# Output projection of the third layer: which PSUM bank each of its four row tiles accumulates in

**Profile.** The page is one execution under the profiler, slowest core; times in us unless marked ns, Lnnn a source line. Parts: engine busy times, 40 slices in busy tenths (PEclk is TensorE's granted clock), DMA queues, the critical chain, the costliest instruction groups (busy, mean ns, idle before and its releaser), DMA issues. The chain is left out here.

```text
span 2914.6 us, 59573 instructions
## 1 busy us (share of the span) xinstructions
PE 2759.4 (95%) x23360; PEld 2363.3 (81%) x23360; DVE 2121.5 (73%) x4962; ACT 1138.3 (39%) x2241; POOL 1379.1 (47%) x1255
## 2 busy tenths in 40 slices
PE   8999999999959999999999959999999999999997
PEld 7888999888848888888888847888888888788776
DVE  5788888888847676676677657778777876667765
ACT  2344444434422322232223214444444444554554
POOL 6755765576537555565555534222222223333333
PEclk9999999999979999999999979999999999999998
DMA  5011211121041111011011021111111111111111
GB/s 149 29 51 51 65 61 50 53 65 58 30 125 32 37 52 29 24 52 30 27 48 36 18 72 54 35 38 48 48 48 32 41 48 48 59 54 56 48 60 46
DMA packets 135015, 146.06 MB, mean 50 GB/s; under 512 B 57296, under 2 KB 132688, under 8 KB 134736
## 3 DMA queue, kind: packets, MB, share of 16 engines
q1 hardware_dynamic: 134736, 142.25, 15.9%
HBM read 91.89 MB, written 50.33 MB: 49 GB/s over the span
## 5 line engine op out<-in xcount | busy, mean ns | idle before, releaser
L1135 DVE TENSOR_TENSOR l_val<-l_ring,l_vec 64x384 f32<-64x384 f32 x512 | 284.5, 556 | 76.0 <-PE l_ring L950 69.0
L950 PE MATMUL l_ring<-whi,l_hhi 128*128 128x384 f32 x1152 | 272.7, 345 | 5.8 <-POOL wlo L79 5.8
L1858 POOL TENSOR_TENSOR h_proba<-h_proba,h_mx 128x512 f32<-128x512 f32 x96 | 100.6, 1048 | 349.3 <-DVE h_mx L1717 349.3
L950 PE MATMUL l_ring<-whi,l_hlo 128*128 128x384 f32 x1152 | 263.8, 337 | 0.0
L950 PE MATMUL l_ring<-wlo,l_hhi 128*128 128x384 f32 x1152 | 263.7, 337 | 0.0
L1466 PE MATMUL h_ring<-h_hhi,whi 128*128 128x512 f32 x576 | 241.8, 420 | 17.6 <-ACT h_q L1614 15.2
L1858 POOL TENSOR_TENSOR h_probb<-h_probb,h_mx 128x512 f32<-128x512 f32 x96 | 100.2, 1043 | 324.0 <-DVE h_mx L1717 324.0
L680 POOL TENSOR_TENSOR l_hlo<-l_hf,l_hhi 128x512 fp32r<-128x512 f32 x96 | 128.5, 1364 | 255.5 <-DVE l_hhi L477 255.5
L445 ACT ACTIVATE l_mt<-l_ring 128x512 f32<-128x512 f32 x192 | 114.8, 598 | 292.6 <-PE l_ring L345 292.6
L1466 PE MATMUL h_ring<-h_hlo,whi 128*128 128x512 f32 x576 | 228.4, 396 | 0.0
L1466 PE MATMUL h_ring<-h_hhi,wlo 128*128 128x512 f32 x576 | 228.2, 396 | 0.0
(11 more groups left out here) (213 smaller groups left out, 6720.6 us busy)
## 6 DMA issues: line engine op xcount, KB each, us to landing
l_hf<-xt SPq DMA_DIRECT2D x16, 864.0 KB, 5.2
l_x<-x SPq DMA_DIRECT2D x16, 768.0 KB, 4.5
h_xa<-x SPq DMA_DIRECT2D x32, 384.0 KB, 4.5
h_xb<-x SPq DMA_DIRECT2D x32, 384.0 KB, 5.1
x<-l_zfa SPq DMA_DIRECT2D x8, 768.0 KB, 3.5
x<-l_zfb SPq DMA_DIRECT2D x8, 768.0 KB, 4.3
l_xa<-x SPq DMA_DIRECT2D x16, 384.0 KB, 3.1
l_xb<-x SPq DMA_DIRECT2D x16, 384.0 KB, 3.3
```

The costliest lines, as they stand in the source:

```text
L950: mm = nc.tensor.matmul(ring[k % RING][:, 0:D], hh[:, c, first:first + P], ww[:, c, :], start=(j == 0), stop=(j == len(terms) - 1))
L1135: ins = nc.vector.tensor_tensor(val[half, (g + b) % GRAPHS, 0:D], ring[k % RING][half, 0:D], bias[half, :], ALU.add)
L1858: nc.gpsimd.tensor_tensor(row, row, mx[:, c, ts, :].rearrange("p t h -> p (t h)").unsqueeze(2) .broadcast_to([P, 2 * HP, S]), ALU.subtract ...
```

**Starting point.**

- time, median of 3: 2915.94 us (2915.21 to 2917.95)
- the profiled execution: its time / its span: 2916.61 us / 2914.6 us
- mean granted TensorE clock: 0.985
- TensorE matmul busy: 2759.4 us (95%)
- VectorE busy: 2121.5 us (73%)
- ScalarE busy: 1138.3 us (39%)
- GpSimd busy: 1379.1 us (47%)
- query and key matmuls, L1466 (`hhi` by `whi`, one of three forms): 241.8 us busy, 576 of them, mean 420 ns

**Reference program.**

```python
def _L2_gnn_ref(x, encoding_bias, Wq, Wk, Wv, bv, Wo, bo):      # the third of four layers
    q = (x @ Wq.T).reshape(B, N, 12, 32)                         # k, v alike (v + bv)
    a = einsum('bnhd,bmhd->bhnm', q, k) * SCALE + encoding_bias[:, None, :, :]
    ...
    o = einsum('bhnm,bmhd->bnhd', softmax(a), v).reshape(B, N, 384)
    return o @ Wo.T + bo                                         # the output projection
...
x = _layernorm(x + _L2_gnn_ref(x, adj, ...), axis=-1)            # x: 128 graphs x 64 rows x 384, f32
```

**Patch.** Row tiles 0 to 3 of `result` accumulated in `ring[0]`, `ring[1]`, `ring[0]`, `ring[1]`; now they accumulate in `ring[0]`, `ring[1]`, `ot[1]`, `ring[0]`. The waits follow: tile 2 waits for the low part of tile 3 (the last read of `ot[1]`), tile 3 for `result_out` 0, the first query projection after it for `result_out` 3 (before: `result_out` 2), the first key projection for `result_out` 1 (before: `result_out` 3), and `output` of tile 1, which writes `ot[1]`, for `result_out` 2.

```diff
         output_banks = (pt[0], pt[1], ot[0], ot[1])
+        result_banks = (ring[0], ring[1], ot[1], ring[0])
...
             def query_key(n, k):
...
                 elif project(n - 2):
-                    pe.wait_ge(w_evac, T * (n - 2) + 3 + k)
+                    pe.wait_ge(w_evac, T * (n - 2) + (4, 2)[k])
...
             def output(n, t):
...
                 if t == 1 and project(n - 1):
-                    pe.wait_ge(olo_done, T * n)
+                    pe.wait_ge(w_evac, T * (n - 1) + 3)
...
             def result(n, t):
                 pe.wait_ge(olo_done, T * n + t + 1)
                 if t < 2:
                     pe.wait_ge(v_evac, T * (n + 1) + 3 + t)
+                elif t == 2:
+                    pe.wait_ge(olo_done, T * (n + 1))
                 else:
-                    pe.wait_ge(w_evac, T * n + t - 1)
-                row_major(lambda c: ohi[:, t, c, :], lambda c: olo[:, t, c, :], weight(n, 3), ring[t % 2][:, 0:D])\
+                    pe.wait_ge(w_evac, T * n + 1)
+                row_major(lambda c: ohi[:, t, c, :], lambda c: olo[:, t, c, :], weight(n, 3), result_banks[t][:, 0:D])\
                     .then_inc(w_done, 1)
...
             def result_out(n, t):
                 dve.wait_ge(x_used, 2 * n + 2)
                 dve.wait_ge(w_done, T * n + t + 1)
-                nc.vector.tensor_tensor(z[n % 2][:, t, :], ring[t % 2][:, 0:D], z[n % 2][:, t, :], ALU.add)\
+                nc.vector.tensor_tensor(z[n % 2][:, t, :], result_banks[t][:, 0:D], z[n % 2][:, t, :], ALU.add)\
                     .then_inc(w_evac, 1)
```

**Forecast.** The prediction took TensorE's chain of waits from tile 3 on to move the whole slot: 1.48 us won less 0.84 given back leaves 0.64 us a slot, 10.2 us by 16 slots, giving 2906 us, range 2901 to 2912.

**Effect.** The edit hardly moved the run time (-0.36%).

| | before | with the change |
|---|---|---|
| time, median of 5 | 2917.36 us (2915.21 to 2918.47) | 2906.51 us (2905.52 to 2907.01) |
| ratio, 95% interval | | 0.9964 [0.9952, 0.9976] |
| the profiled execution's span | 2914.6 us | 2903.9 us |
| mean granted TensorE clock | 0.985 | 0.985 |
| TensorE matmul busy | 2759.4 us | 2755.8 us |

The kernel is 10.85 us faster, and the clock is the same. The lines of `kernel.py` moved by 1 to 3: the output projection is L1475 after the change, the query and key projections L1467, the copies L1770.

What follows compares the result with a forecast made beforehand.

Steps and rivals of the forecast that it cites:

- the gain comes from the waits and not from the banks: Output projection, tiles 2 and 3: removing TensorE's two waits gives the gain; new banks with old waits would take about 2933 us.
- the copy of tile 1 (the second of the four, 0 to 3) would not move: VectorE's copies of the output projection: copy 1 stays where it is, reached only after the maxima, at 2081.26.
- the query projection would start 0.64 us earlier in each slot: First query projection after the output projection: 0.64 us a slot is left, by 16 slots 10.2 us.
- 1.48 us won: Output projection: tile 2's late start of 0.87 us and tile 3's of 0.61 us both disappear in each slot.
- 0.84 us given back: First query projection: its new wait for the copy of tile 3 returns 0.84 us of the gain in each slot.
- the pace of 1.66 us a tile: Output projection on TensorE: a tile takes 1.66 us, so tile 3 would start at 2080.30 and end at about 2082.0.
- the query projection would start at 2082.97 in the slot read: First query projection: copy 3 takes 0.56 us more, to 2082.83, then 0.14 us to the matmul; 2083.61 before.
- the same is won in 16 slots: Slots with the output projection: each of 16 keeps 0.64 us, 10.2 us in all.
- VectorE's earlier finish is worth nothing: VectorE finishes its four copies 1.6 us earlier but later waits for TensorE's scores, so nothing is counted.
- part of the gain might be lost in later waits for the values' copies: Later in the slot: waits for the values' copies absorb part of the gain, the range's upper end, 2912 us.
- The way to the other side: VectorE holds copy 3 to 2084.44, query projection starts 0.97 us later, about 2931 us; slower by over 0.2% had chance 0.04.

**Why the prediction was right, and which term was mis-sized.**

The main cause of the measured 10.85 us: TensorE no longer stands twice in each slot of the third layer for VectorE to empty a bank of the output projection, and two thirds of that is given back, since the query projection that follows now stands until the last tile's bank is emptied (VectorE's addition of a bank to the residual is called its copy here). The number that shows it: with the last tile also in a bank that was free, so that neither it nor the query projection waited for a copy, the kernel took 2886.2 us. All the waits together are therefore worth 30.4 us of the 2916.6 us that the kernel before took beside it, and the change keeps a third. Times "after the scores" below are counted from the start of the slot's last scores on TensorE.

- **That the gain comes from the waits and not from the banks.** Right. With the new banks and the old waits the kernel took 2932.0 us, 15.4 us more than before: both old waits and the new one were paid.
- **That the copy of tile 1 (the second of the four, 0 to 3) would not move, as VectorE reaches it only after its maxima.** Right, and it matters: it started 7.04 us after the scores with the change and 7.05 us before. With only tile 2 moved to a free bank, the 1.0 us won there was waited away at tile 3, and the time was 2915.6 against 2916.6 us of before, with an interval of the ratio that holds 1.
- **That the query projection would start 0.64 us earlier in each slot, after 1.48 us won and 0.84 us given back.** The mechanism was right and both terms were too small. The 1.48 us were the idle times as the profile lists them (0.87 and 0.61 us). By start times, the query projection started 9.40 us after the scores with the waits and 7.39 us without any, so they cost 2.01 us. A listed idle time begins at the modelled end of the last matmul, 0.34 us after its start, while in a running stream the next one starts 0.17 us after it; and after a stop the next matmuls come 0.08 to 0.10 us later than in a running stream. For the same reason the pace of 1.66 us a tile, read from a tile that had just been released, was too slow; a running tile takes 1.56 us. What was given back was 1.27 us a slot (20.3 us by 16), not 0.84. The two errors, 0.53 and 0.43 us a slot, nearly cancelled, and that is luck: the kept part was 0.73 us, not 0.64.
- **That the query projection would start at 2082.97 in the slot read, right behind the copy of the last tile.** Said too late by 0.19 us: copies that follow one another start 0.46 us apart, not 0.56 us, and the matmul started 0.05 us after the copy's listed end, not 0.14. The restart of the query projection, 0.10 us, was not counted. Together 0.09 us a slot better than said.
- **That the same is won in 16 slots.** One slot too many; the row of waits of before, 30 waits at two a slot, already named only 15. In the last one the scores are those of the fourth layer, VectorE has one reduction less to do and is early, and the copy of the last tile waits for its matmuls; there the query projection starts 8.27 us after the scores, 8.00 before, and with the 0.10 us of its restart the change costs 0.37 us. 15 x 0.73 - 0.37 = 10.6 us, where 10.2 was predicted.
- **That VectorE's earlier finish is worth nothing.** Right. With 1.94 us of more work on VectorE behind its copies in each slot the time was 2906.1 us, as with the change.
- **That part of the gain might be lost in later waits for the values' copies.** It was not: these waits were 5.2 us in 15 waits before and with the change.
- **The way to the other side: something else on VectorE holds the last copy at its old time, and the kernel takes 2931 us.** It did not happen: the last copy followed the one before it by 0.46 us and started 7.97 us after the scores, where it was 9.67 us before. With the old waits put back the last copy was late again, though because its own matmuls were late, and the time was 2932.0 us; so the price was right, and its condition was not met.

The Trainium skill, in "Perfetto Trace Analysis", section "Matmuls", asks that independent groups of matmuls rotate through different PSUM banks, so that the copy out of one overlaps the matmuls of the next. The traces agree with it for all four tiles in four banks (2886.2 us), and add that the group behind them counts: rotation that hands the last bank back to the next group gave 2906.5 us, and rotation of one tile alone 2915.6 us.

**What to carry to other kernels.**

Follow a freed wait to the next one: look where the engine would stop next, and when the thing it waits for there ends, and take only the difference. When banks are dealt out, give the last tile of a group a bank that the following group does not open with, since an engine that empties banks in order frees that one last. Measure a stall by start times against the same work in a running stream, not by the listed idle time alone, and look whether the first and the last pass of a loop have the same neighbours.

**What the runs showed of the hardware.**

- A stop of TensorE costs more than its idle time. With the query projection released by a copy, its second matmul came 0.33 us after the first; running on without a stop, 0.23 us. Three matmuls of 384 columns took 0.60 us to the next three after a stop (2079.51 to 2080.11) and 0.52 us without one (2073.15 to 2073.67). The Trainium skill, in "TensorE: Matmul & The Clock Gate", section "Architectural detail: the array is 16× 32×32, not 1× 128×128", says that TensorE can pull weight loads ahead of matmuls in flight. The trace agrees: the weight load of the query projection started 0.17 us ahead of its matmul when the stream ran on (2083.44 and 2083.61), and at the same time as it after a stop (2077.46 both, with the change). That this is the whole of the 0.1 us was not tested.
- VectorE's additions of 128x384 are listed with 0.55 us each, but follow one another at 0.46 to 0.47 us (2075.93, 2076.40, 2076.86).
- From the start of a copy to the matmul that it released it was 0.69 to 0.70 us for tiles 2 and 3 of the output projection (before, and with the old waits put back) and 0.60 to 0.61 us for the query projection (with the change, and with the old waits put back). Why these differ stays open.
